# Attention rows transposed by TensorE in place of a DRAM round trip with transposed loads

### What is the reference?

```python
h = _layernorm(x) * (1 + ca) + sa                      # adaLN, x is (4, 4096, 1024)
x = x + ga * attn(h)
h = _layernorm(x) * (1 + cb) + sb
x = x + gb * ffn(h)

def attn(h):                                           # H = 8 heads of D = 128
    q, k, v = h @ Wq.T, h @ Wk.T, h @ Wv.T             # q, k scaled
    # queries in chunks of 12; a chunk sees 24 keys: its own 12 and the 12 before it
    logits = einsum(q, k_ctx) + rel_shift(einsum(q, rel_k))
    logits = tanh(logits / 50) * 50
    attn = softmax(logits)
    out = einsum(attn, v_ctx).reshape(B, S, H * D)
    return out @ Wpost.T

def ffn(h):                                            # token shift, then
    return sigmoid(xr @ W_r) * (square(relu(xk @ W_k)) @ W_v)
```

### What does the change do?

The store, the DRAM tensor and the transposing loads go, with their semaphores. Four slots after a group's scores, where the sync queue issued the store, TensorE transposes the group's eight heads with the identity into one bank of the `PD` ring (`turn`), and ScalarE copies the bank into the one or two token tiles that the group's rows belong to (`turned`). The projection waits for ScalarE's copies, and the next use of an `ao` buffer for the transposes.

```diff
-ATT, MSK, NRM, BDE, HEV, STS, NRX, SAV, HDO = 3, 2, 3, 0, 0, 5, 3, 4, 1
+ATT, MSK, NRM, BDE, HEV, STS, NRX, ATP, HDO = 3, 2, 3, 0, 0, 5, 3, 4, 1
...
+    def av_dests(gn):
+        b, gi, g0, nq = GRP[gn]
+        lo = BLK[b][0] + g0
+        return [(tl, max(lo, 128 * tl) - lo, max(lo - 128 * tl, 0), min(lo + nq, 128 * tl + 128) - max(lo, 128 * tl))
+                for tl in range(lo // 128, (lo + nq - 1) // 128 + 1)]
...
+        def turn(gn):
+            nq = GRP[gn][3]
+            t.wait_ge(d_nrm, gn + 1)
+            ps = pd(("at", gn), a_at, gn + 1)
+            for h in range(H):
+                m = t.transpose(out=ps[:].bitcast(BF16)[:, nq * h:nq * h + nq],
+                                in_=ao[gn % 2][0:nq, 128 * h:128 * h + 128], identity=cID[0:nq, 0:nq])
+            m.then_inc(p_at, 1)
+
         def post(ps, tl, hf):
             r = ROWS[tl]
-            t.wait_ge(s_av[tl % 3], 16 * (tl // 3 + 1))
+            t.wait_ge(a_at, last_of(tl) + 1)
...
             if s - ATT in SC_AT:
                 attend(SC_AT[s - ATT])
+            if s - ATP in SC_AT:
+                turn(SC_AT[s - ATP])
...
             if gn >= 2:
-                v.wait_ge(s_ao[gn % 2], 16 * (gn // 2))
+                v.wait_ge(p_at, gn - 1)
...
+        def turned(gn):
+            nq = GRP[gn][3]
+            a.wait_ge(p_at, gn + 1)
+            ps = BANK[("at", gn)][:].bitcast(BF16)[:, 0:8 * nq].rearrange("p (h w) -> p h w", h=H)
+            for tl, lo, at, m in av_dests(gn):
+                if tl >= 3:
+                    a.wait_ge(p_po, 2 * tl - 4)
+                i = a.copy(out=avt[tl % 3][:].rearrange("p (h w) -> p h w", h=H)[:, :, at:at + m], in_=ps[:, :, lo:lo + m])
+            i.then_inc(a_at, 1)
...
             if s in SC_AT:
                 soft(SC_AT[s])
+            if s - ATP in SC_AT:
+                turned(SC_AT[s - ATP])
...
-        def store_av(gn):
-            b, gi, g0, nq = GRP[gn]
-            q.wait_ge(d_nrm, gn + 1)
-            q.dma_start(out=a2d[BLK[b][0] + g0:BLK[b][0] + g0 + nq, :], in_=ao[gn % 2][0:nq, :]).then_inc(s_ao[gn % 2], 16)
-
-        def load_av(tl):
-            gn, r = last_of(tl), ROWS[tl]
-            q.wait_ge(s_ao[gn % 2], 16 * (gn // 2 + 1))
-            if gn:
-                q.wait_ge(s_ao[(gn - 1) % 2], 16 * ((gn - 1) // 2 + 1))
-            if tl >= 3:
-                q.wait_ge(p_po, 2 * tl - 4)
-            q.dma_start_transpose(out=avt[tl % 3][:].rearrange("p (h w) -> p h w", h=H)[:, :, 0:r],
-                                  in_=a2d[128 * tl:128 * tl + r, :]).then_inc(s_av[tl % 3], 16)
...
-            if s - SAV in SC_AT:
-                gn = SC_AT[s - SAV]
-                store_av(gn)
-                for tl in range(NTILE):
-                    if last_of(tl) == gn:
-                        load_av(tl)
```

More of the change, by code:

```diff
@@ L107, in build_program @@
     x2d = nc.dram_tensor("x2d", [T, HID], F32, kind="Internal").ap()
-    a2d = nc.dram_tensor("a2d", [T, HID], BF16, kind="Internal").ap()
     mir = [nc.dram_tensor(f"mir{i}", [1, MIR], BF16, kind="Internal").ap() for i in range(4)]
@@ L172, in build_program @@
     s_s0 = [sem(f"shx_first{i}") for i in range(2)]
-    s_ao = [sem(f"ao_stored{i}") for i in range(2)]
-    s_av = [sem(f"avt_full{i}") for i in range(3)]
     p_tr, p_col, p_gate = sem("pe_tr"), sem("pe_col"), sem("pe_gate")
@@ L178, in build_program @@
     p_k2, p_r, p_v2 = sem("pe_k2"), sem("pe_r"), sem("pe_v2")
+    p_at, a_at = sem("pe_rows_turned"), sem("act_rows_turned")
     d_cst, d_seq, d_ve, d_xn = sem("dv_const"), sem("dv_seq"), sem("dv_vareps"), sem("dv_xn")
```

### What does the profiler show before the change?

How to read it: one execution, slowest core, us unless ns; L and a number is a source line. 1 busy time by engine, 2 the same in 40 slices (tenths; PEclk the granted TensorE clock), 3 DMA queues, 4 the chain that set the end, 5 groups by cost and what they waited for, 6 DMA issues and landing times.

```text
span 613.1 us, 9744 instructions; the slowest of 8 cores (598.0 to 613.1 us)
## 1 busy us (share of the span) xinstructions
PE 497.5 (81%) x3032; PEld 274.8 (45%) x3032; DVE 376.3 (61%) x654; ACT 230.3 (38%) x486; POOL 68.0 (11%) x102
## 2 busy tenths in 40 slices
PE   1106699986757899999898699779769999999996
PEld 1103256544523555555555355435325454545452
DVE  4784003679252667579875349937188897767263
ACT  2121830214522562354436323423405454454421
POOL 4035000001201111013002110001010101010000
PEclk9999899987967899999999799989898999999999
DMA  8999993994698678686974964568726352312021
GB/s 202 338 309 158 170 162 59 262 364 139 190 250 171 195 235 243 148 297 183 274 303 81 169 201 126 177 137 216 218 60 225 74 205 53 142 20 104 1 104 38
DMA packets 64466, 107.39 MB, mean 175 GB/s; under 512 B 35936, under 2 KB 36576, under 8 KB 64416
## 3 DMA queue, kind: packets, MB, share of 16 engines
q1 hardware_dynamic: 56160, 89.59, 48.3%
q0 software_dynamic: 8256, 17.18, 15.7%
HBM read 89.62 MB, written 22.04 MB: 182 GB/s over the span
## 4 chain that ended last, share of the span: by engine, by line
PE 51%; DMA 21%; DVE 12%; issue 7%; SPq 3%; ACT 3%; POOL 1%; DVEq 1%; ACTq 0%; POOLq 0%
PE PD L335 10%; PE PD L439 7%; PE PD L415 6%; PE PAV L439 6%; PE PD L346 5%; DMA a2d<-ao 5%; DMA av<-a2d 5%; PE PSC L439 4%; PE PD L427 3%; PE PAV L427 3%; DMA wt<-wmod 2%; DMA xc<-x_in 2%; DMA wt<-wq 2%; DMA st<-wcol 2%; PE PSC L427 2%
## 5 line engine op out<-in xcount | busy, mean ns | idle before, releaser
L335 PE MATMUL PD<-h,wt 128*128 128x420 bf16 (+2 forms) x592 | 113.9, 348 | 5.4 <-ACT h L885 2.8
L415 PE MATMUL PD<-wt,av 128*128 128x512 bf16 (+1 forms) x264 | 71.4, 429 | 18.9 <-DMA av<-a2d 18.9
L335 PEld LDWEIGHTS PD<-h,wt 128*128 128x128 bf16 x592 | 57.6, 100 | 52.0 <-issue 10.5
L346 PE MATMUL PD<-wt,h 128*120 128x512 bf16 (+1 forms) x320 | 74.1, 386 | 1.5 <-DVE k L654 1.5
L1031 POOL TENSOR_TENSOR mv<-mv,c_nh 128x1 f32<-128x1 f32 (+1 forms) x34 | 30.8, 906 | 335.5 <-DVE mv L555 335.5
L654 DVE TENSOR_SCALAR k<-PD 128x420 bf16<-128x420 f32 (+1 forms) x40 | 23.8, 598 | 50.9 <-PE PD L335 50.8
L346 PEld LDWEIGHTS PD<-wt,h 128*120 128x120 bf16 (+1 forms) x320 | 41.3, 134 | 27.1 <-issue 3.5
L885 ACT ACTIVATE h<-PAV,col_sa,col_ca 128x128 bf16<-128x128 bf16 (+7 forms) x120 | 40.3, 476 | 34.3 <-PE PAV L308 34.0
L693 DVE TENSOR_TENSOR xc<-PD,xc 128x512 f32<-128x512 f32 (+1 forms) x33 | 22.5, 689 | 49.0 <-PE PD L415 47.6
L415 PEld LDWEIGHTS PD<-wt,av 128*128 128x128 bf16 (+1 forms) x264 | 27.5, 108 | 55.8 <-issue 34.3
L896 ACT CAST vt<-PD 120x512 bf16<-120x512 f32 (+1 forms) x40 | 23.5, 590 | 76.4 <-PE PD L346 70.6
(11 more groups left out here) (144 smaller groups left out, 820.1 us busy)
## 6 DMA issues: line engine op xcount, KB each, us to landing
st<-wcol SPq DMA_DIRECT2D x24, 512.0 KB, 7.5
xc<-x_in SPq DMA_DIRECT2D x17, 512.0 KB, 5.3
x2d<-xc SPq DMA_DIRECT2D x16, 512.0 KB, 5.7
out<-st SPq DMA_DIRECT2D x16, 512.0 KB, 2.7
xt<-x_in SPq DMA_DIRECT2D x15, 512.0 KB, 7.8
st<-wmod SPq DMA_DIRECT2D x12, 512.0 KB, 7.2
wt<-wcol SPq DMA_DIRECT2D x8, 512.0 KB, 13.4
st<-wpost SPq DMA_DIRECT2D x8, 512.0 KB, 9.6
```

Source lines behind the costliest of these rows:

```text
L335: m = t.matmul(out=ps[:, 0:n], lhsT=w[:, 1024 * ct + 128 * ot:1024 * ct + 128 * ot + 128], rhs=hb[b % 3][:, CW * ct + lo:CW * ct + lo + n] ...
L346: mm = t.matmul(out=ps[0:m, 0:512], lhsT=hb[b % 3][:, CW * ct + g0:CW * ct + g0 + m], rhs=wt[2][:, 1024 * ct + 512 * hf:1024 * ct + 512 * ...
L415: m = t.matmul(out=ps[0:r, 0:512], lhsT=avt[tl % 3][:, 128 * h:128 * h + r], rhs=wt[3][:, 1024 * h + 512 * hf:1024 * h + 512 * hf + 512], ...
```

### How long did it take before?

| | before |
|---|---|
| median of 3 runs (range) | 615.93 us (612.98 to 618.56) |
| the profiled execution | 614.62 us, span of its slowest core 613.1 us |
| spans of the 8 cores | 598.0 to 613.1 us |
| PE busy | 497.5 us (81%) |
| DVE busy | 376.3 us (61%) |
| ACT busy | 230.3 us (38%) |
| chain that ended last | PE 51%, DMA 21%, DVE 12%, issue 7%, SPq 3%, ACT 3% |
| of it `a2d<-ao` and `av<-a2d` | DMA 4.7% and 4.6% |
| HBM read, written | 89.62 MB, 22.04 MB |

### Did it help?

The kernel now needs 1.5% less time.

| | before | after |
|---|---|---|
| median | 615.93 us | 606.99 us |
| ratio to before, 95% interval | | 0.9847 (0.9808 to 0.9885) |
| the profiled execution | 614.62 us | 606.99 us |
| span of its slowest core | 613.1 us | 605.4 us |
| spans of the 8 cores | 598.0 to 613.1 us | 594.3 to 605.4 us |

The kernel became 1.5% faster. One of the five executions after was disturbed (637.78 us); the other four lie between 606.83 and 607.29 us. On another chip the same kernel measured 601.28 us, ratio 0.9829 (0.9788 to 0.9869).

The account below looks back on a forecast made before the run. TensorE was taken to lead from about 158 to 460 us, 254 us busy of 302. The terms -18.9 - 8 - 1 + 12.8 + 4 gave -11 us, so 605 us, likely between 593 and 617.

Parts of the forecast that it names:

- The 18.9 us go: TensorE, 158 to 460 us: its four stalls for the transposed tokens, 18.9 us, vanish with the DRAM round trip.
- 8 us of clock: Projection matmuls, 430 ns against 379 ns elsewhere after stalls: 8 of 13 us counted as regained.
- the former third stall: Third of TensorE's four waits for transposed tokens; granted clock read as 0.81 in the stretch around it.
- I count 1 us: Sync queue no longer stands still for row stores; weight stages and residual loads issue earlier: 1 us gained.
- 12.8 us go onto the busiest engine: TensorE: 160 added PE transposes at 80 ns each, as the token transposes, cost 12.8 us.
- 4 us of new stalls: TensorE before the transposes: VectorE's normalisation lags in 8 of 18 groups, 0.5 us each, 4 us added.
- Little of ScalarE's copies would show: ScalarE: 20 groups of copies of roughly 1 us; under half busy there, so little shows.
- a sum of -28 for what goes and +17 for what comes: Whole forecast: -18.9 wait, -8 clock, -1 queue; +12.8 transposes, +4 new stalls.

### Why was the prediction right, and where its steps were not?

The change was forecast at 605 us and measured 606.99 us (before 615.93 us): faster, inside the range, by 9 us where 11 were said. That the total came so close is luck: two terms were off by over 20 us each, in opposite directions. The cause of the measured outcome is that the round trip through DRAM cost 27.3 us and its replacement costs 16.8. With neither the trip nor the transposes (the projection reading one tile filled early) the kernel took 585.8 us beside 613.7 for the kernel before on that chip, ratio 0.9556; the changed kernel took 601.3 us there, ratio 0.9829.

- **"The 18.9 us go", from TensorE's wait for the transposed tokens, and 8 us of clock with them.** This step failed: 27 us were put on the wait, which was worth 3.2. With that wait alone taken away, and stores, transposing loads and queue left as they were, the kernel took 609.4 us, ratio 0.9948: 3.2 us. On the profiled core TensorE then stood 8.1 us for ScalarE's evictions of Q, and 7.6 us for VectorE. The wait on the tokens was one face of a late sync queue; the next face was nearly as long. The clock did come back at the place that was read: in the changed kernel the projection's matmuls went from 430 to 385 ns and cover 60.0 us in place of 69.6, and the granted clock rose from 0.81 to 1.00 around the former third stall (of the levels 1.2 and 2.4 GHz, more of the time is at the upper). But with the wait alone gone, the projection regained as much and the rest of TensorE lost it again: 61.7 us in place of 68.1 for the one, 431.6 in place of 424.6 for the other (means of eight cores), at the same mean granted clock of 0.953. With the transposing loads dropped too, the mean rose to 0.962, and with the whole trip gone to 0.972.
- **"I count 1 us" for the sync queue, since few engine waits end on it.** This is the other step that failed: removing traffic and queue waits on top of the wait was worth 24 us. Two parts were shown. With each transposing load issued one group later, so that the queue stands 24 to 34 us for row stores in place of 76 to 89, 10.4 us came back. With the 17 transposing loads dropped and the queue's waits for the stores kept, 20.1 us came back. The parts overlap, and how the loads' cost divides between the DMA engines and the queue was not separated. What had been read over stood in the trace before the change: the chain that ended last held 4.7% in the store and 4.6% in the load, and the sync queue waited 75.0 us for row stores from 158 to 460 us.
- **"12.8 us go onto the busiest engine" for 160 transposes.** They cost 6.7 us: with the transposes reading weights that were long in place, the kernel took 591.4 us, against 585.8 without them. Their cover was sized nearly right (10.3 us for 144), but part of it filled time in which TensorE would have waited: its waits without the first one for weights were 56.5 us with them and 62.8 without (means of eight cores).
- **4 us of new stalls before them.** They were 11.7 us in the trace, and taking them away gave 10.1 us. The estimate put a delay on the 8 groups in which VectorE lagged; 14 of 18 waited. One unit of about 3 us between attention and transposes was too short here for VectorE to take the reciprocals and run 0.96 + 0.41 us behind what stands ahead in its order.
- **Little of ScalarE's copies would show.** This held: ScalarE rose from 230.3 to 247.2 us busy, and TensorE waited 0.9 us for its copies and 3.0 us for an eviction of Q.

So a sum of -28 for what goes and +17 for what comes was met by -27.3 and +16.8, with four of its parts off by 6 to 24 us, in opposite directions: the wait with its clock 24 too large, the queue and traffic 23 too small, the transposes' work 6 too large, the stalls 6 too small. Each of the measured parts is uncertain by 3 to 4 us.

The Trainium skill, Advanced Engine Details and Errata, section X-Bar Transpose (TRN2), says that transposing DMAs are as fast as regular ones. The traces here disagree: the loads' packets of 256 bytes took 27 us of the 16 DMA engines' time for 4.2 MB, where the 2 KB packets, nearly all stores of the same rows, took 12.5 us for 4.3 MB. Dropping the loads gained 20.1 us.

The Trainium skill, DMA: Bandwidth & Descriptors, section Two DMAs through the same engine are not ordered, tells the issuing engine to wait for the first DMA's semaphore before it issues one that reads the result. The kernel before does this, and its queue stood still for 72 to 79 us at these waits (eight cores).

The Trainium skill, TensorE: Matmul & The Clock Gate, section Part 4: PE-mode transpose, gives about 275 ns for one 128x128 transpose inside a kernel. An estimate by that figure would be 160 x 275 ns = 44 us. The trace shows 205 to 231 ns for one of the smaller ones here, but 10.3 us covered by 144 issued in eights, 72 ns each, and all 160 with ScalarE's copies cost the kernel 6.7 us.

### What carries over to other kernels?

A wait that the trace puts on one engine is not what its removal is worth: ask what is next in line from the same source, here a DMA queue that stood still between two dependent transfers and held back everything issued after them. When a transfer chain is taken out, price its traffic and its hold on the queue as well as the wait at its end. And when an engine is made to wait for another's result, count how far ahead in its order that result is ready: here one unit was too little and gave back 10 of 27 us.

### What did the runs show of the hardware?

- Transposing DRAM loads of 128 rows by 1,024 bf16 went out as about 1,000 packets each, nearly all of 256 bytes. 17 of them (4 MB) took 27 us of the 16 DMA engines' time and cost the kernel 20.1 us with nobody waiting for their result.
- Eight PE transposes in a row of 96 or 108 rows cover 0.5 to 0.6 us together, though each is shown with 205 to 231 ns.
- Fewer waits came with more clock in one pair of kernels and not in another. Dropping the 17 transposing loads alone cut TensorE's waits from 74.8 to 64.5 us (without the first one for weights) and its busy time from 493.3 to 489.8 us, with the mean granted clock up from 0.953 to 0.962 (all means of eight cores): 10.3 + 3.5 = 13.8 of the 20.1 us gained. Taking only the wait on the tokens away had cut the waits from 79.5 to 74.8 us, with the mean clock at 0.953 in both.
